# Order of the attention units, and where the second feed-forward's first gates and value tiles stand

## What was changed

The own half's units of all four groups come first, then the other half's. So each unit loads its own keys, eight loads in place of seven. The first half's projection, norm and logits move eight steps forward (with one more step before the projection), its gates are finished inside the attention, and two value tiles are made there (at the steps 73 to 80) and one of them is scaled there. Of the value tiles behind the attention two are left, and their scaling stands elsewhere among the second norm's steps. The copy of the own half's attention output goes from VectorE to ScalarE, and ScalarE's copy of the other half's stands ahead of a table load. ScalarE's copy of the transposed input moves behind group 1's first stack.

```diff
-UNITS = ((0, 0), (0, 1), (1, 0), (2, 0), (3, 0), (1, 1), (2, 1), (3, 1))
-KEY_LOADS = (0, 1, 2, 3, 1, 2, 3)
+UNITS = ((0, 0), (1, 0), (2, 0), (3, 0), (0, 1), (1, 1), (2, 1), (3, 1))
-FIRST_HALF = 4
+FIRST_HALF = 3
-BACK_STEP, PROJECT_STEP, RESIDUAL_STEP, XN_STEP, XT_STEP, LOGITS_STEP = (FIRST_SUMS + i for i in (2, 3, 4, 7, 9, 11))
-EARLY_PICKS = 6
+BACK_STEP, PROJECT_STEP, RESIDUAL_STEP, XN_STEP, XT_STEP, LOGITS_STEP = (FIRST_SUMS + i for i in (2, 4, 5, 8, 10, 12))
+EARLY_PICKS, PICKS_STEP, WEIGHTS_STEP = 6, 69, 72
+FIRST_VALUES = {73: (0, 0), 75: (0, 1), 77: (1, 0), 80: (1, 1)}
+EVICT_STEP = 81
...
# SyncE: set_keys
-                g = KEY_LOADS[m]
+                g = UNITS[m][0]
-                    sp.wait_ge(mb_mm, UN * m)
+                    sp.wait_ge(mb_mm, UN * (m - 1))
-            set_queries(0)
-            set_queries(1)
-            set_keys(0)
-            set_queries(2)
-            set_keys(1)
-            for n in range(3, 7):
+            for n in range(2):
+                set_queries(n)
+                set_keys(n)
+            for n in range(2, 6):
                 set_queries(n)
             set_keys(2)
+            set_queries(6)
+            set_keys(3)
             set_queries(7)
-            for m in range(3, len(KEY_LOADS)):
+            for m in range(4, len(UNITS)):
                 set_keys(m)
...
# TensorE
+                if s in FIRST_VALUES:
+                    w, half = FIRST_VALUES[s]
+                    values(FULL + w, half)
-            values(FULL, 0)
+            values(FULL + 2, 0)
             turn_back(1, (7,))
-            values(FULL, 1)
+            values(FULL + 2, 1)
             project(1, (6,))
             for half in range(2):
-                values(FULL + 1, half)
+                values(FULL + 3, half)
...
# ScalarE
-            copy_transposes()
             for s in range(END):
                 if s - 1 in STACK_AT:
                     stack(*STACK_AT[s - 1])
+                if s == min(STACK_AT) + 2:
+                    copy_transposes()
...
+                if s == BACK_STEP + 1:
+                    copy_back(0)
+                if s == EVICT_STEP:
+                    values(FULL)
+            values(FULL + 1)
+            copy_back(1)
             tables_for(ACT.Sqrt)
-            copy_back(1)
+            values(FULL + 2)
...
# VectorE
-                if s == LOGITS_STEP + 1:
+                if s == PICKS_STEP:
                     plus_one(2)
                     for i in range(EARLY_PICKS):
                         pick(2, i)
-            for s in range(EARLY_PICKS, PICKS):
...
+                if s == WEIGHTS_STEP:
+                    for i in range(EARLY_PICKS, PICKS):
+                        pick(2, i)
+                        for j in TOTALS_AT.get(i, ()):
+                            total(2, j)
+                    for i in range(WEIGHTS):
+                        weight(2, i)
+                if s == EVICT_STEP:
+                    values(FULL)
+            over_sums(len(UNITS) - 1)
+            query(H)
+            values(FULL + 1)
+            residual(1)
             invert(2, 1)
             normalise(2, 1)
-            for s in range(WEIGHTS):
-                weight(2, s)
+            values(FULL + 2)
             commit_x(2)
-            values(FULL)
...
-                if s < 4:
-                    values(FULL + 1, (s, s + 1))
-                if s == 4:
+                if s == 0:
                     row_max(FULL)
-                if 5 <= s < 9:
-                    values(FULL + 2, (s - 5, s - 4))
-                if s == 9:
+                if 2 <= s < 6:
+                    values(FULL + 3, (s - 2, s - 1))
+                if s == 7:
                     query(H + 1)
             for s in range(WEIGHTS):
                 weight(3, s)
             row_max(FULL + 1)
-            values(FULL + 3)
...
# GpSimd
+                if s == UN - 1 or unit_at(s, MAXIMA_STEP):
+                    split_maxima(0 if s == UN - 1 else unit_at(s, MAXIMA_STEP))
                 if s - 2 in STACK_AT:
                     stack_parts(*STACK_AT[s - 2])
-                if s == UN or unit_at(s, MAXIMA_STEP):
-                    split_maxima(0 if s == UN else unit_at(s, MAXIMA_STEP))
```

More of the change, by code:

```diff
@@ L160, in unit_at @@
     return n if rest == 0 and 0 <= n < len(UNITS) else None
-def load_of(n):
-    return max(0, n - 1)
 def second_tile(s):
@@ L833, in turned @@
                 g, half = UNITS[n]
-                m = load_of(n)
+                m = n
                 o, left_by = take("turned", i, EXPONENTS)
@@ L904, in _ @@
                     for c in keys if unit_at(s, step) is not None else ():
-                        if s == LOGITS_STEP and c == keys[1]:
-                            prep_logits(1, (0,), TILES_RANGE[0])
                         gathered(unit_at(s, step), c)
@@ L917, in _ @@
                     transpose_part(2, 0, (2,))
-            values(FULL, 0)
+                if s == LOGITS_STEP:
+                    prep_logits(1, (0,), TILES_RANGE[0])
+                if s in FIRST_VALUES:
+                    w, half = FIRST_VALUES[s]
+                    values(FULL + w, half)
+            values(FULL + 2, 0)
             turn_back(1, (7,))
-            values(FULL, 1)
+            values(FULL + 2, 1)
             project(1, (6,))
             for half in range(2):
-                values(FULL + 1, half)
+                values(FULL + 3, half)
             spin("spin", 6, (7,), BEFORE_NORM[1])
@@ L930, in _ @@
             score(FULL)
[L931 to L935, removed]
+            query(H + 1)
             score(FULL + 1)
@@ L1228, in _ @@
             prep_exp(2, TILES_RANGE[1])
-            values(FULL)
-            values(FULL + 1)
-            values(FULL + 2)
+            values(FULL + 3)
             values_hi(FULL)
@@ L1610, in over_sums @@
                                          mrd[:].unsqueeze(3).to_broadcast([P, UT, GH, DH]), ALU.mult)).then_inc(on_ready, 1)
-            def copy_back(i):
-                c = slice(*(P * t for t in TILES_RANGE[i]))
-                v.tensor_copy(oO[:, c], place("back", i)[:, c])._wait_ge(ont_mm, i + 1).then_inc(oo_ready, 1)
             def residual(i):
@@ L1649, in _ @@
                     over_sums(unit_at(s, SUMS_STEP))
-                if s == BACK_STEP + 1:
-                    copy_back(0)
                 if s == RESIDUAL_STEP:
@@ L1661, in _ @@
                         pick(2, i)
-            for s in range(EARLY_PICKS, PICKS):
[L1663 to L1668, removed]
-                if s == 9:
-                    residual(1)
+                if s == WEIGHTS_STEP:
[11 more added lines that the diff above has]
+            residual(1)
             invert(2, 1)
             normalise(2, 1)
-            for s in range(WEIGHTS):
-                weight(2, s)
+            values(FULL + 2)
             commit_x(2)
-            values(FULL)
             plus_one(3)
```

## The program it belongs to

```python
def reference(x, ...):            # x: 4 x 512 x 128
    x = x + 0.5 * ffn(layernorm(x))
    x = x + attention(layernorm(x), W_qkv, b_qkv, W_out, b_out)   # 16 heads of 8
    return x + 0.5 * ffn(layernorm(x))

def ffn(x):                       # 8 heads of 128, 8 experts each, the best 2 are taken
    gate_v, gate_o = top2_of_sigmoid(x @ sel_v.T), top2_of_sigmoid(x @ sel_o.T)
    q, k = heads(x @ q_w.T), heads(x @ k_w.T)
    v = sum_e(gate_v[e] * (x @ v_w[h, e]))
    ctx = softmax(q k^T / sqrt(128)) v
    return sum_he((ctx * gate_o[e]) @ o_w[h, e])
```

## The kernel as it stood

| what | number |
|---|---|
| median of three runs | 377.02 us (375.95 to 399.79) |
| profiled execution | 377.19 us, span of its slowest core 375.7 us |
| busy: TensorE, VectorE, ScalarE, GpSimd | 95%, 78%, 78%, 63% of the span |
| chain that ended last | TensorE 72%, VectorE 14%, ScalarE 6%, DMA 3% |
| first scores of the attention | 193.5 us |
| last transposes of the attention | 256.4 us |

### Its profile

One profiled execution on the slowest core, in us unless ns is written; L12 is line 12 of the kernel. 1 busy time (PEld: TensorE's weight loads), 2 busy tenths in 40 slices (PEclk: granted clock), 3 DMA queues, 4 the chain that ended last, 5 costly groups with the idle time before them and its releaser, 6 DMA issues.

```text
span 375.7 us, 6976 instructions; the slowest of 8 cores (373.0 to 375.7 us)
## 1 busy us (share of the span) xinstructions
PE 355.1 (95%) x1933; PEld 276.2 (74%) x1933; DVE 293.4 (78%) x853; ACT 291.2 (78%) x855; POOL 237.4 (63%) x423
## 2 busy tenths in 40 slices
PE   6987999999999999999998999999889988999997
PEld 5655777878888888776666777665577877888886
DVE  4978868787878787869868988758887667787775
ACT  4576898989999998976688766676768787798874
POOL 1095479999999999975748010100356667887784
PEclk9997899999999999999999999999999999999999
DMA  6865325564555347653503231230011053436330
GB/s 163 236 198 140 98 70 178 161 205 132 184 154 166 117 140 238 180 228 126 208 16 80 52 70 35 55 115 0 4 51 61 2 224 147 162 140 227 113 114 14
DMA packets 27961, 46.99 MB, mean 125 GB/s; under 512 B 2065, under 2 KB 22930, under 8 KB 23826
## 3 DMA queue, kind: packets, MB, share of 16 engines
q1 hardware_dynamic: 27778, 46.54, 39.4%
q10 hardware_dynamic: 144, 0.00, 0.0%
HBM read 26.81 MB, written 16.91 MB: 116 GB/s over the span
## 4 chain that ended last, share of the span: by engine, by line
PE 72%; DVE 14%; ACT 6%; DMA 3%; issue 3%; POOL 1%; SPq 0%; ACTq 0%; DVEq 0%; POOLq 0%
PE bank L574 15%; PE bank L576 14%; PE bank L575 14%; PE bank L651 5%; PE bank L855 4%; PE bank L841 4%; PE bank L820 4%; PE bank L665 3%; PE bank L666 3%; PE bank L664 3%; DMA rawv<-in_L_ffn_v_w 2%; DVE mmax L1588 2%; DVE ot L1519 2%; DVE vt L1503 2%; ACT pp L1083 1%
## 5 line engine op out<-in xcount | busy, mean ns | idle before, releaser
L1503 DVE SCALAR_TENSOR_TENSOR vt<-bank,gate,vt 128x128 f32<-128x128 f32 x256 | 72.2, 343 | 32.3 <-ACT vt L1069 31.1
L1069 ACT ACTIVATE vt<-bank,gate 128x128 f32<-128x128 f32 x256 | 73.3, 382 | 9.2 <-POOL vsum L1759 3.9
L1758 POOL TENSOR_TENSOR vt<-vt 128x256 f32<-128x256 f32 x64 | 47.5, 742 | 44.4 <-DVE vt L1503 44.4
L1102 ACT ACTIVATE ot<-bank,gn 128x128 f32<-128x128 f32 x192 | 55.2, 381 | 10.1 <-PE bank L576 8.5
L1519 DVE SCALAR_TENSOR_TENSOR ot<-bank,gn,ot 128x128 f32<-128x128 f32 x184 | 51.4, 342 | 4.8 <-ACT ot L1102 4.6
L1551 DVE TENSOR_TENSOR pt<-bank,pt 128x512 fp32r<-128x512 f32 x48 | 33.0, 688 | 19.9 <-ACT pt L1090 19.7
L574 PE MATMUL bank<-wv,xhl 128*128 128x512 f32 x108 | 44.5, 412 | 2.4 <-DVE ot L1519 1.0
L1588 DVE TENSOR_REDUCE mmax<-bank 128x1 f32<-128x512 f32 x64 | 41.0, 685 | 6.1 <-PE bank L820 6.0
L1188 ACT ACTIVATE pm<-bank 128x512 f32<-128x512 f32 x64 | 34.1, 609 | 14.1 <-PE bank L841 14.1
L576 PE MATMUL bank<-wv,xhl 128*128 128x512 f32 x108 | 43.0, 398 | 0.0
L575 PE MATMUL bank<-wv,xhl 128*128 128x512 f32 x108 | 42.8, 396 | 0.0
(11 more groups left out here) (208 smaller groups left out, 861.9 us busy)
## 6 DMA issues: line engine op xcount, KB each, us to landing
wv_split<-wv SPq DMA_DIRECT2D x8, 1024.0 KB, 5.5
wo_split<-wo SPq DMA_DIRECT2D x8, 1024.0 KB, 8.3
wo<-wo_split SPq DMA_DIRECT2D x8, 1024.0 KB, 6.1
wv<-wv_split SPq DMA_DIRECT2D x6, 1024.0 KB, 9.0
rawv<-in_L_ffn_v_w SPq DMA_DIRECT2D x8, 512.0 KB, 6.9
rawo<-in_L_ffn_o_w SPq DMA_DIRECT2D x8, 512.0 KB, 9.6
wv_third<-wv_split SPq DMA_DIRECT2D x2, 1024.0 KB, 6.9
alone_k<-qk SPq DMA_DIRECT2D x28, 64.0 KB, 2.0
```

What stands on the lines that cost most here:

```text
L1069: last = activation(vt[:, w % 2, e * P:(e + 1) * P], o[:, e * P:(e + 1) * P], ACT.Copy, scale=gate[:, f, k, h * E + e:h * E + e + 1])
L1102: last = activation(ot[:, u % 3, e * D:(e + 1) * D], o[:, e * D:(e + 1) * D], ACT.Copy, scale=gn[:, j % 2, k, e:e + 1])
L1503: last = v.scalar_tensor_tensor(o, p[:, e * P:(e + 1) * P], gate[:, f, k, h * E + G + e:h * E + G + e + 1], o, ALU.mult, ALU.add)
L1758: own.then(g_.tensor_tensor(a[:, 0:2 * P], a[:, 0:2 * P], a[:, 2 * P:4 * P], ALU.add)._wait_ge(v_dve, w + 1))
```

## A guess before measuring

TensorE was taken to bound the steady attention, VectorE and copies its start, TensorE with ScalarE its end, a serial chain ending on VectorE what follows. 377.0 + 4.5 - 3.2 = 378.3 us; predicted 378.2, range 374.8 to 381.5.

## Timing with the edit

Change in run time: +1.4%.

The changed kernel takes 382.04 us (median of four runs, 381.01 to 383.01) against 376.88 us: ratio 1.0135, interval 1.0106 to 1.0164. It is slower by 5.2 us, which is outside the range that was predicted (374.8 to 381.5) by half a microsecond. One of the four runs of the kernel before, 399.79 us, was in the chip's slower state and is not in the ratio.

What follows compares the result with a forecast made beforehand.

Steps and rivals of the forecast that it cites:

- the late start: Attention's start: the second unit waits for group 1's query copies, 2.5 us lost, with no room behind to win it back.
- the sum: Attention's start: last query copy lands at 202.1 us, against unit 1's first maximum at 199.51 us before; 2.5 us lost.
- the own half's projection and norm among the last score steps: Attention's end: this work shares the score steps' banks and VectorE, costing 0.4 us.
- two value tiles inside the attention's end: Attention's end: twelve products, 2.8 us, about 1.2 us of them fitting into TensorE's waits; the stretch grows by 1.6 us.
- Behind the attention: Stage after the attention: picks start about 2 us earlier and carry one tile less; 3.2 us come back.

## Looking back

### Why the kernel became slower, and where the prediction was wrong

**The main cause.** The new order of the units makes the start of the attention late, and it never wins that back; this is 2.62 us, half of the 5.1 us by which the profiled end moved. The attention works in eight units, each four heads for half of the queries. The second unit now belongs to another group of heads, so its queries can be copied only behind that group's projections, and SyncE copies in one line. The last of them lands 8.02 us after the first scores, where it landed 5.39 us after, and TensorE starts the unit 0.13 us later. The third unit's queries, next but one in that line, go out 9.80 us after the first scores in place of 6.77 us. With the order changed alone the kernel took 380.64 us against 377.3 us, 3.3 us more. What this is above the 2.62 us goes with half the clock behind one long wait, which the changed kernel avoids.

The other half is work that was moved into the attention's end: it costs 5.53 us there (3.13 and 2.40 us, below) and gives back 3.04 us behind it.

**What holds.** That the change is slower, within 2%, and that the late start is kept: 2.5 us were predicted, 2.62 us measured, and the three units that follow take 19.62 us in both kernels. The prediction took the queries of the second unit as the binder, and they are the first one. There is a second right behind it: with their wait removed (each step waiting for its own head) the kernel took 382.42 us, no better, and its third unit starts 0.13 us behind the landing of its own queries. That the sum was right to 0.1 us was in part luck. It let the second unit's last copy land at 202.1 us of the kernel before, 8.6 us after the first scores, where it landed 8.02 us after them, and set that against the unit's first maximum, which comes 0.5 us behind its first product; the two errors cancel.

**The step that failed: the own half's projection and norm among the last score steps.** The prediction had put them at 0.4 us, for sharing banks and VectorE with the scores. The unit in which they stand takes 9.67 us in place of 6.54, so the term was 3.13 us: the mechanism was named, its size was nearly eight times too small. The scores use three accumulator banks in turn, and this work took two of them. The first was free only when the newest score's maximum was done (TensorE waited 1.27 us for that), and the second came back only with the residual (0.74 us). With both taken from the ring of the exponents, the three banks of the turned scores, the interval fell to 8.18 us, so the banks were 1.5 us of it. The other 1.6 us hold 0.52 us of waiting for the residual; the rest is taken to be the moved products themselves. Before the change they stood behind the last score step, and that unit took 6.52 us, no longer than its neighbours.

**The term that was sized too low: two value tiles inside the attention's end.** 1.6 us were predicted from their products and the gaps; it was 2.40 us. TensorE waits 0.98 us there: the second tile's last half needs a bank that is freed by scaling with the gates, the gates were finished at 259.76 us, and TensorE, which works in order, kept the last gathered values behind it. With that half moved behind the last gathered values the kernel took 380.72 us, and the attention ended 1.4 us earlier.

**Behind the attention.** 3.2 us back were predicted, 3.04 us came back: 4.08 us up to the first value product, of which 1.04 us are lost again later. They are lost at three places. The first products behind ScalarE's exponentials wait 1.36 us in place of 1.08; the next such products come another 0.28 us later; and a score step of the second feed-forward a little further on waits 0.50 us in place of 0.11. The gates come 2.9 us earlier behind the attention and the products 4.1 us, so the products would run ahead of what scales them. That reason was read from the traces and not tested.

**The sum.** Predicted 4.5 us later at the attention's end and 3.2 us back, measured 8.15 and 3.04. The missing parts lie in the stretch of the last score steps and the last gathered values, 3.5 us together. With the projection in the other banks and the last half tile moved, both at once, the ratio fell from 1.0135 to 1.0064. The end was then 2.2 us later than in the kernel before: 2.6 us from the late start, 2.7 us that are still lost at the attention's end, and 3.1 us back.

### What to carry to other kernels

These are rules taken from this one kernel. A reordering is paid first at its start: list, for each unit in the new order, the copy that feeds it and what stands ahead of that copy in the queue that issues it. Small serial work moved into a full stretch costs more than its products, when it takes a bank from a short ring: count how long each bank is held, from the newest score's reader to the chain's last reader. Work whose bank hangs on another engine's late result belongs behind the critical products in an in-order engine, not ahead of them.

### What the runs showed of the hardware

A wait of TensorE of 3.2 us ended in half the clock on 15 of 16 cores. On core 7 of the kernel with the order alone the granted clock was 0.50, the lower of its two levels (1.2 GHz), from 200 to 206 us, and a product took 0.63 us in place of 0.40. Only one core, of the kernel with ScalarE's copy of the transposed input moved back to the start, waited 3.27 us and kept 1.00, and its first unit ended at 24.77 us behind the first scores, as in the changed kernel. On the other cores of these two kernels it ended 0.7 to 2.0 us later. Two waits of 1.5 us, with nine products of a later group's projections and four of scores between them, kept 1.00 on all eight cores of the changed kernel. So the new place of that copy splits the long wait. With the copy moved back the kernel took 383.95 us in place of 382.04; the intervals of the two ratios overlap, but the profiled end was 0.2 to 2.0 us later. The page "TensorE: Matmul & The Clock Gate" of the Trainium skill, section "What's actually happening", says that an idle TensorE falls to 1.2 GHz; these traces agree on 15 of the 16 cores, with 0.50 granted behind the wait.

How late the first unit ended differed by up to 1.8 us among the cores of one of those kernels (24.8 to 26.6 us with the copy moved back), and by 0.1 us in the changed kernel, whose clock did not fall there. A spread between cores that run the same program was here a sign of the clock.

Four copies of a unit's queries took SyncE 2.4 us to issue, and each landed 1.8 to 1.9 us after its issue; the key copies beside them took 2.0 us by the profile's median. The page "DMA: Bandwidth & Descriptors" of the Trainium skill, section "Anatomy of one DMA — SWDGE (gpsimd) path", gives about 2.0 us as the fixed part of one transfer, measured there on another queue; the 1.8 to 2.0 us of these copies come near it.
